# Decay attention: the keys' product on GpSimd, level 6 copied by ScalarE, five steps moved between the tiles

**Trace summary.** The page is one execution under the profiler, slowest core; times in us unless marked ns, Lnnn a source line. Parts: engine busy times, 40 slices in busy tenths (PEclk is TensorE's granted clock), DMA queues, the critical chain, the costliest instruction groups (busy, mean ns, idle before and its releaser), DMA issues. The chain is left out here.

```text
span 3211.1 us, 83441 instructions
## 1 busy us (share of the span) xinstructions
PE 3002.0 (93%) x27212; PEld 2361.5 (74%) x27212; DVE 2536.5 (79%) x5859; ACT 2251.8 (70%) x6953; POOL 1974.9 (62%) x3125
## 2 busy tenths in 40 slices
PE   5569999999999999999999999999997999767999
PEld 3458888888888888888888888888876444455444
DVE  5669999999999999999999999999754454594554
ACT  4768888888888888888888888888643343412443
POOL 1588888888888888888888888888831000100000
PEclk8879999999999999999999999999998899957999
DMA  5457776767677766767777767677532332002322
GB/s 108 120 153 174 188 186 169 181 173 179 172 188 180 174 177 180 175 174 182 184 182 173 179 175 177 175 183 178 151 93 73 149 134 114 10 3 77 149 113 112
DMA packets 588205, 482.87 MB, mean 150 GB/s; under 512 B 464785, under 2 KB 504369, under 8 KB 581633
## 3 DMA queue, kind: packets, MB, share of 16 engines
q1 hardware_dynamic: 579328, 474.39, 55.8%
q10 hardware_dynamic: 8448, 3.15, 0.4%
HBM read 285.53 MB, written 191.86 MB: 149 GB/s over the span
## 5 line engine op out<-in xcount | busy, mean ns | idle before, releaser
L931 DVE SCALAR_TENSOR_TENSOR conv_k<-PP,tk,conv_k 128x256 f32<-128x256 f32 x1536 | 722.7, 479 | 61.8 <-ACT conv_k L766 33.6
L704 POOL TENSOR_TENSOR X<-X,tmp 96x31 f32<-96x31 f32 (+15 forms) x992 | 535.5, 540 | 77.7
L931 DVE SCALAR_TENSOR_TENSOR conv_v<-PP,tv,conv_v 128x256 f32<-128x256 f32 x1152 | 538.9, 477 | 44.9 <-ACT conv_v L766 35.3
L701 POOL TENSOR_TENSOR tmp<-At,X 96x31 f32<-96x31 f32 (+15 forms) x992 | 487.9, 492 | 63.1 <-DMA At<-n_d 4.9
L1100 PE MATMUL PP<-xn,wk 128*128 128x268 f32 x1024 | 341.9, 418 | 42.1 <-DVE conv_k L931 31.1
L687 POOL TENSOR_TENSOR rk<-ss,half 96x8 f32<-96x8 f32 x128 | 209.3, 1635 | 172.5 <-DVE ss L899 172.5
L669 POOL TENSOR_TENSOR Sg<-S,gend 128x512 f32<-128x512 f32 x256 | 266.8, 1042 | 60.4 <-DVE S L890 60.4
L738 ACT ACTIVATE recA<-TG,es 96x128 f32<-96x128 f32 x1024 | 285.4, 369 | 6.0 <-DVE es L924 6.0
L766 ACT ACTIVATE conv_k<-PP,tk 128x256 f32<-128x256 f32 x512 | 245.7, 482 | 58.7 <-PE PP L1100 51.9
L730 ACT ACTIVATE recA<-TG 128x128 f32<-128x128 f32 x1024 | 266.3, 273 | 24.2 <-PE TG L1151 24.2
L1064 PE MATMUL RB<-rhs,Yf 96*96 96x128 f32 x2048 | 269.0, 274 | 14.4 <-DVE rhs L879 14.4
(11 more groups left out here) (289 smaller groups left out, 6764.7 us busy)
## 6 DMA issues: line engine op xcount, KB each, us to landing
kqg_d<-kqgA SPq DMA_DIRECT2D x128, 512.0 KB, 6.1
kqgB<-kqg_d SPq DMA_DIRECT2D x128, 512.0 KB, 4.4
rec_d<-recA SPq DMA_DIRECT2D x128, 480.0 KB, 3.3
recB<-rec_d SPq DMA_DIRECT2D x128, 480.0 KB, 5.8
f1gates<-f1gates_d SPq DMA_DIRECT2D x24, 1024.0 KB, 6.6
f2gates<-f2gates_d SPq DMA_DIRECT2D x24, 1024.0 KB, 6.8
gdec<-gdec_d SPq DMA_DIRECT2D x128, 128.0 KB, 5.5
apk_d<-apkA SPq DMA_DIRECT2D x128, 128.0 KB, 3.3
```

The lines of the kernel that those rows point to most:

```text
L701: nc.gpsimd.tensor_tensor(t, At[q % 2][:, j, j + 1:].unsqueeze(2).broadcast_to(sh), X[q % 2][:, j, 0:cols].unsqueeze(1).broadcast_to(sh), ...
L704: nc.gpsimd.tensor_tensor(x, x, t, ALU.subtract).then_inc(sub_ev, 1)
L931: return nc.vector.scalar_tensor_tensor(acc, src[:, :, j:j + SPAN], w[:, j:j + 1], acc, ALU.mult, ALU.add)
```

**Timings so far.**

| what | value |
|---|---|
| time, median of 3 runs (lowest, highest) | 3211.24 us (3210.7, 3217.59) |
| span of the profiled execution | 3211.1 us |
| decay attention up to its last step's merge | about 2742 to 2894 us of the span |
| busy, 2840 to 2860 us: TensorE, VectorE, ScalarE, GpSimd | 13.05, 19.79, 0, 0 us of 20 |
| granted TensorE clock, 2780:2800, 2800:2820, 2820:2840, 2840:2860, 2860:2880 | 0.91, 0.89, 0.67, 0.50, 0.50 |
| start of VectorE's copies of V, tiles 0 to 7 | 2758.28, 2764.16, 2769.94, 2778.12, 2788.84, 2797.01, 2805.75, 2811.36 |
| start of the masked copies of steps (0,3) and (1,3), after the last tile | 2815.59, 2820.13 (2.19 us idle before the second) |
| start of the masked copies of steps (5,3), (6,0), (6,1), (6,2), (6,3) | 2870.46, 2873.61, 2876.76, 2879.91, 2883.04 |
| end of the last merge (7,3) | 2893.98 |

**Task.**

```python
w = sigmoid(xn @ Wx @ Ww + bw)      # (B, T, 2 heads, 64)
k = xn @ Wk;  v = xn @ Wv;  r = sigmoid(xn @ Wr)
for t in range(T):
    state = (1 - w[t])[..., None] * state + k[t][..., None] * v[t][..., None, :]
    out[t] = einsum('bhd,bhde->bhe', r[t], state)
y = out @ Wo
```

**Change tried.** The left keys' product of `merge` goes to GpSimd, with a semaphore of its own, and VectorE's product of F waits for it. MASKED falls from 7 to 6: level 6 becomes "far", copied by ScalarE as two rectangles of 32 partitions for each step, behind the spread of that sequence. Five more steps stand between the tiles: (2,0), (3,0), (4,0), (2,1), (3,1), all on PSUM pair 3. GpSimd's power for a tile stands one tile earlier in its program. The mask of level 6 is no longer loaded.

```diff
-    MASKED, W = 7, 64
+    MASKED, W = 6, 64
...
-        pair_of = lambda n: 3 if n < 2 * B else n % 4
+        WITHIN = [[], [], [(0, 0)], [(1, 0), (2, 0)], [(0, 1), (3, 0)], [(1, 1), (4, 0)], [(0, 2), (2, 1)], [(1, 2), (3, 1)]]
+        TIGHT = sum(len(w) for w in WITHIN)
+        pair_of = lambda n: 3 if n < TIGHT else n % 4
...
         def steps():
             for i in range(NT):
                 yield "tile", i
-                for l in range(2):
-                    b, odd = divmod(i - 2 - l, 2)
-                    if not odd and 0 <= b < B - 1:
-                        yield "near", (l, b)
-            yield "near", (0, B - 1)
-            yield "near", (1, B - 1)
-            for l in range(2, LV + 1):
+                for x in WITHIN[i]:
+                    yield "near", x
+            done = [x for w in WITHIN for x in w]
+            for l in range(LV + 1):
                 for b in range(B):
-                    yield ("near" if l < MASKED else "far"), (l, b)
+                    if (l, b) not in done:
+                        yield ("near" if l < MASKED else "far"), (l, b)
...
         # ScalarE, far(l, b)
                 act.wait_ge(p_mm, n + 1)
+                act.wait_ge(spread_ev, 128 // W * (b + 1))
...
-            for b in range(B):
-                far(LV, b)
+            for l, b in FAR:
+                far(l, b)
...
         # GpSimd
+            def keys(l, b):
+                if not l:
+                    return
+                pool.wait_ge(up_ev, ups[l - 1, b] + 1)
+                pool.wait_ge(p_mm, products(l, b) + 1)
+                k = halves(kB, l, b)[:, :, 0, :]
+                nc.gpsimd.tensor_tensor(k, k, last_of_half(l, b, 1), ALU.mult).then_inc(kup_ev, 1)
...
+            root(0)
+            for kind, x in steps():
+                if kind == "tile":
+                    root(x + 1)
+                else:
+                    keys(*x)
...
         # VectorE, merge(l, b)
-                nc.vector.tensor_tensor(kv[:, :, 0, :], kv[:, :, 0, :], end, ALU.mult)
-                nc.vector.tensor_tensor(rv[:, :, 1, :], rv[:, :, 1, :], mid, ALU.mult).then_inc(t_ev, 1)
-                dve.wait_ge(t_ev, ups[l, b] - len([x for x in ups if x[0] == 0 and ups[x] < ups[l, b]]) + 1)
-                nc.vector.tensor_tensor(fv[:, :, 1, :], fv[:, :, 1, :], mid, ALU.mult).then_inc(up_ev, 1)
+                r, f, mid = halves(rF, l, b)[:, :, 1, :], halves(F, l, b)[:, :, 1, :], last_of_half(l, b, 0)
+                nc.vector.tensor_tensor(r, r, mid, ALU.mult)
+                dve.wait_ge(kup_ev, kups[l, b] + 1)
+                nc.vector.tensor_tensor(f, f, mid, ALU.mult).then_inc(up_ev, 1)
```

More of the change, by code:

```diff
@@ L1609, in decay_attention @@
         loads = [(w[:, i, :], d["b_" + n]) for i, n in enumerate(("Wx", "Ww", "Wk", "Wv", "Wr", "Wo"))] + [
-            (bw[:, :], d["b_bw"].unsqueeze(1)), (masks[:, :, :].rearrange("p a b -> p (a b)"), d["c_bmasks"]), (bmask[:, :], d["c_bdiag"])]
+            (bw[:, :], d["b_bw"].unsqueeze(1)), (masks[:, :, :].rearrange("p a b -> p (a b)"), d["c_bmasks"][:, 0:MASKED * W]), (bmask[:, :], d["c_bdiag"])]
         def fetch(sp):
@@ L1631, in decay_attention @@
             sem(n) for n in ("zx", "zx_ready", "z_mm", "f_ready", "k_mm", "k_ready", "r_mm", "r_ready", "v_mm", "v_ready", "neg_bias"))
-        p_mm, p_ev, far_ev, up_ev, t_ev, cleared, spread_ev = (
-            sem(n) for n in ("p_mm", "p_ready", "far_ready", "up_ready", "rk_updated", "p_cleared", "p_spread"))
+        p_mm, p_ev, far_ev, up_ev, kup_ev, cleared, spread_ev = (
+            sem(n) for n in ("p_mm", "p_ready", "far_ready", "up_ready", "k_updated", "p_cleared", "p_spread"))
         kt_mm, kt_ev, u_mm, u_ev, s_ev, a_mm, o_ev, y_mm, y_ev, z_ev = (
@@ L1656, in steps @@
                 yield "tile", i
-                for l in range(2):
-                    b, odd = divmod(i - 2 - l, 2)
-                    if not odd and 0 <= b < B - 1:
-                        yield "near", (l, b)
-            yield "near", (0, B - 1)
-            yield "near", (1, B - 1)
-            for l in range(2, LV + 1):
+                for x in WITHIN[i]:
+                    yield "near", x
+            done = [x for w in WITHIN for x in w]
+            for l in range(LV + 1):
                 for b in range(B):
-                    yield ("near" if l < MASKED else "far"), (l, b)
+                    if (l, b) not in done:
+                        yield ("near" if l < MASKED else "far"), (l, b)
         order = [x for kind, x in steps() if kind == "near"]
         near_no = {x: n for n, x in enumerate(order)}
-        ups = {}
+        ups, kups = {}, {}
         for kind, x in steps():
@@ L1672, in decay_attention, with halves, last_of_half, products @@
                 ups[x] = len(ups)
+                if x[0]:
+                    kups[x] = len(kups)
+        def halves(t, l, b):
+            return t[:, b * T:(b + 1) * T].rearrange("p (n two h) -> p n two h", two=2, h=1 << (l - 1))
+        def last_of_half(l, b, right):
+            hs = 1 << (l - 1)
+            return halves(F, l, b)[:, :, right, hs - 1:hs].broadcast_to([128, T // (2 * hs), hs])
+        def products(l, b):
+            return near_no[l, b] if l < MASKED else far_no[l, b]
         @block.tensor
@@ L1873, in _, with root @@
         def _(pool):
-            nc.gpsimd.memset(mhalf[:, :], -0.5).then_inc(mhalf_ev, 1)
-            pool.wait_ge(mhalf_ev, 1)
-            for i in range(NT):
+            def root(i):
+                if i >= NT:
+                    return
                 pool.wait_ge(ve_ev, i + 1)
@@ L1880, in _ @@
                 nc.gpsimd.memset(P[:, 4 * i:4 * i + 4, :, :], 0.0).then_inc(cleared, 1)
+            def keys(l, b):
+                if not l:
+                    return
+                pool.wait_ge(up_ev, ups[l - 1, b] + 1)
+                pool.wait_ge(p_mm, products(l, b) + 1)
+                k = halves(kB, l, b)[:, :, 0, :]
+                nc.gpsimd.tensor_tensor(k, k, last_of_half(l, b, 1), ALU.mult).then_inc(kup_ev, 1)
+            nc.gpsimd.memset(mhalf[:, :], -0.5).then_inc(mhalf_ev, 1)
+            pool.wait_ge(mhalf_ev, 1)
+            root(0)
[4 more added lines that the diff above has]
+                    keys(*x)
         @block.vector
```

**Outcome.** The kernel needs nearly the same time, 0.37% less.

| | kernel before | changed kernel |
|---|---|---|
| median of 4 runs each (lowest to highest) | 3210.97 us (3210.51 to 3217.59) | 3201.56 us (3199.02 to 3203.68) |
| ratio, 95% interval | | 0.9963 [0.9949, 0.9978] |
| span of the profiled execution | 3211.1 us | 3197.2 us |
| first copy of V to the last product of F ("the stretch") | 2758.28 to 2893.98: 135.7 us | 2757.76 to 2880.34: 122.6 us |
| of it, between the first and last copy of V (tiles 0 to 7) | 53.1 us | 63.1 us |

The kernel became 9.4 us faster by the medians, and between 7 and 16 us by the interval; 15.7 us had been forecast. The stretch in the trace is the sharper measure: the work ahead of it, which the change does not touch, varies from run to run (the first copy of V starts at 2757.76 us in this profile of the changed kernel and at 2763.61 us in a second one, shown further down), and that moves every total time.

What follows compares the result with a forecast made beforehand. The prediction took VectorE to bound the levels after the tiles: 21.7 us taken off it, less 1.5, 2.5 and 2 us given back, made 15.7 us faster, 3195.5 us, 8 times in 10 between 3189 and 3204.

Steps and rivals of the forecast that it cites:

- 28 products of the keys: Keys' products of all steps leave VectorE for GpSimd, 0.60 us each in pipelined cadence: 16.8 us saved.
- 4 masked copies of level 6: Level 6's masked copies leave VectorE, 1.22 us each: 4.9 us saved.
- order and waits of the moved steps, low clock: Between the tiles: single PSUM pair and (2,0) needing (1,0) cost 2.5 us together; TensorE at low clock costs 2 us.
- VectorE bounds the levels: After the tiles VectorE starts a near step every 3.15 us without idle time; TensorE at half clock needs 1.97 us.
- The keys' product on GpSimd costs a near step nothing: Near steps: GpSimd's product, about 1.04 us, fits beside VectorE's masked copy and rF product, 1.9 us; step about 2.5 us.
- In the last four steps TensorE sets the pace: Last four steps: VectorE needs 1.3 us each, TensorE 1.97; with the last keys' product lying open, about 1.5 us lost.
- Moving five steps between the tiles gains little: Between the tiles VectorE's step is in series with the tile: tiles 5.8 us apart without a step, 8.2 to 8.7 with.
- The tile with (1,0) and (2,0): Between the tiles: step (2,0) needs (1,0) finished, a wait of about 1.4 us.
- Low clock, 2 us: Between the tiles: more idle TensorE can bring low clock, which made one tile about 1.6 us longer; 2 us given.
- The other side, GpSimd pacing the steps at 4 us: All 28 steps: strided, broadcast operands make GpSimd's product about 4 us, steps about 4.2 us, time about 3225; slower: chance 0.04.

Runs made afterwards that it cites:

- second profile: The unaltered changed kernel run once more beside the kernel before, on another chip: 3200.28 us, ratio 0.9948, stretch 120.3 us.

**Why the kernel got faster, and by less than forecast.**

**Main cause.** VectorE bound the levels, and the change took the products of the keys off it: with that product back on VectorE and all else as changed, the levels (first tile's copy of V to the last product) took 131.3 us instead of 122.6 (120.3 in a second profile of the changed kernel), against 135.7 before the change. About half of what the move to GpSimd could bring was lost again: while GpSimd's product and VectorE's products of rF and F ran side by side, each held the other up. With GpSimd's product cut to one column, every wait kept, the levels took 111.2 us (of the 20.1 us between that and 131.3, 8.7 were had and 11.4 lost, or 11.0 and 9.1 by the second profile), and the kernel came to 0.9920 of the kernel before instead of 0.9963 (0.9948 in a second comparison).

How the 13.1 us come about, in the starts of VectorE's instructions. "Held up" is the time beyond 0.60 us from a product's start to the next start, where VectorE did not wait; the last column is the second profile of the same kernel.

| term | forecast | first profile | second profile |
|---|---|---|---|
| 28 products of the keys, 0.60 us each | -16.8 | -16.8 | -16.8 |
| 4 masked copies of level 6, 1.22 us each | -4.9 | -4.9 | -4.9 |
| F no longer waits for the product of rF to be written, 0.13 us x 28 | not seen | -3.7 | -3.7 |
| products held up by GpSimd | 0 | +9.0 | +9.2 |
| VectorE idle for the keys' product | in the 1.5 below | +1.0 | +1.0 |
| TensorE's pace and the last keys' product, at the end | +1.5 | 0 | 0 |
| order and waits of the moved steps, low clock (what is left of the sum) | +4.5 | +2.3 | -0.2 |
| sum | -15.7 | -13.1 | -15.4 |

**VectorE bounds the levels: right.** Behind the last copy of V it was idle for 2.6 of 82.6 us before and for 4.5 of 59.5 us after. With the copies of level 6 put back on it, though, the length grew by 1.4 to 3.7 us and not by the 4.9 us of the copies, for the reason given below.

**The keys' product on GpSimd costs a near step nothing, as it fits beside the masked copy and the product of rF: this step failed.** I compared durations and looked only for a wait. VectorE hardly waited for the keys (once, 0.97 us, in 28 steps), but its products were stretched, by 9.0 us in all: in one near step they took 1.44 and 1.55 us to the next start, in the last steps five of them took 1.46 to 1.47 us, instead of 0.60. The masked copy, with one source in PSUM, took 1.24 us on average to the next start, 1.21 before. The price of GpSimd's product was mis-sized too: taken from a row of 1.04 us with another access pattern, it was 1.5 us at levels 1 and 2, 1.27 at level 3, 1.15 at level 4 and 1.11 at level 5, with the copy beside it (at levels 1 to 3 its last part lay beside the product of rF, so alone it may be a little less). At low levels it thus reaches past the copy into the product of rF, which took 0.90 to 0.92 us at level 1.

The Trainium skill, page "SBUF — State Buffer", section "Who interferes with whom", says that a VectorE instruction with two SBUF inputs contends with a GpSimd instruction that reads SBUF, and that one with at most one SBUF input, outside the two-port modes, does not. This case's traces agree: the products with both inputs in SBUF were stretched to up to 1.97 us, the masked copies stayed at 1.33 to 1.37 us (1.29 to 1.34 before). The same section says that the order of issue decides who blocks. The traces fit that in part. One GpSimd product, begun at 2864.84 us behind a product of VectorE (2864.66), lasted 4.45 us beside an unbroken row of VectorE's products at full pace. After VectorE had once waited, GpSimd's next product began first (2869.25 against 2869.32), and VectorE's products came 1.47 us apart. But at 2875.24 GpSimd began behind a product of VectorE again (2875.18), and there the next one of VectorE (2875.79) was held up. Who goes next is thus not settled by these runs.

**In the last four steps TensorE sets the pace, 1.5 us: wrong.** TensorE was done with its last far step 5.25 us before the end of VectorE's last product. The eight steps without a masked copy took VectorE 15.1 us (2865.26 to 2880.34) instead of 8 x 1.2 us, because of the same contention: with no copies between them, its products had GpSimd's beside them for most of that time. That is also why the level 6 copies were worth so little: putting them back on VectorE made the levels only 1.4 to 3.7 us longer.

**Moving five steps between the tiles gains little: right.** With the move undone the levels took 121.1 us and the kernel 3196.3 us (ratio to the kernel before 0.9947, against 0.9963 and 0.9948 in two comparisons of the changed kernel). The move put 10.9 us between the tiles and took 9.4 us from behind them, since VectorE's step stands in series with a tile there; by the second profile of the changed kernel these are 10.2 and 11.0 us, so its sign is open. The tile with (1,0) and (2,0) was the dear one, as forecast: VectorE waited 2.19 us for the second step's product (1.61 in the second profile), where about 1.4 had been put down, and the copies of V were 13.54 us apart (2777.61 to 2791.15). The forecast's reading of the tiles before the change, 8.2 to 8.7 us with a step, left out the last tile, which came 5.61 us behind its neighbour.

**Low clock, 2 us: in one profile of the changed kernel it cost 2.2 us more than in the other.** Before the change it made one tile 10.72 us long, 2.0 us more than the other tile with a step of level 1 (8.74), not 1.6. TensorE's granted clock was 0.88 from 2742 to 2820 us before and 0.89 after. The low clock (0.50, 1.2 GHz) moved: before, it met tile 4 after 2.40 us of idle TensorE; after, step (2,0) and the matrices behind it, after 2.97 us of idle. In the first profile of the changed kernel the matrices of steps (2,0) and (0,3) took 1.99 and 1.98 us and VectorE waited 2.19 and 0.93 us for them; in the second they took 1.41 and 1.16 us, and it waited 1.61 and about 0.1 us. For step (1,3) it waited 2.19 and 1.37 us, at a granted clock of 0.63 and 0.90 from 2820 to 2840 us. Together these waits make 2.2 of the 2.3 us by which the two profiles differ, and so nearly all of the difference between the two values of the last term above.

**The other side, GpSimd pacing the steps at 4 us, did not come:** on average its product took 1.56 us, held up itself.

The range held the time, in part by luck: in the levels 9.0 us of hindrance that the sum lacked were met by 3.7 us gained unseen, 0.5 us less at the end and 2.2 us less for the moved steps and the clock, which leaves 2.6 us. That the total's 9.4 us lies below the 13.1 us of the levels has no tested cause. The profiled execution was the fastest of its four (3199.02 us, median 3201.56), the levels began 5.9 us apart in the two profiles of the changed kernel, and its second comparison gave 15.6 us by the medians.

**What to carry to other kernels.**

Before work is moved from a busy VectorE to an idle GpSimd, look at what VectorE will be doing at that moment and where its operands lie: here it lost 0.03 us for each copy out of PSUM and 9.0 us in all at products from SBUF. Take GpSimd's price from a row with the same access pattern. If steps are moved to fill gaps, check first that the engine has gaps in its own chain: VectorE, busy for only 47.6 of 78 us around the tiles, was still in series with them.

**What the runs showed of the hardware.**

- A one-column product on GpSimd took 0.19 us where nothing held it up (the median of 28), and up to 3.8 us beside an unbroken row of VectorE's products; 512 columns took 1.07 us at best. The time for 512 rose with the shortness of the contiguous pieces: 1.11 us at 16 elements, 1.15 at 8, 1.27 at 4, 1.5 at 2 and 1; the last three include a short overlap with a product of VectorE.
- When products on both engines alternate, both come at the same pace: VectorE's started every 1.47 us (2869.32, 2870.79, 2872.26), and GpSimd's at 2870.28, 2871.75 and 2873.21. That is more than either takes alone (0.60 and 1.07 us) and less than the sum, 1.67 us: the numbers are as if the two engines took turns for most of each product. No run here shows the port itself, nor which operand of GpSimd's product (keys, decays, or the result) it was that met VectorE's.
- A row's duration is not its cost. With all three products on VectorE, and none on GpSimd, their rows grew from 0.68 to 0.89 us within the levels, while they kept starting 0.60 us apart. Stretching that costs time shows in the distance between the starts.
